# Start of a four-layer kernel: loads reordered, ternary weights made by ScalarE, first geometry kept in SBUF, offset matrices in pieces

**Profile.** How to read it: one execution, slowest core, us unless ns; L and a number is a source line. 1 busy time by engine, 2 the same in 40 slices (tenths; PEclk the granted TensorE clock), 3 DMA queues, 4 the chain that set the end, 5 groups by cost and what they waited for, 6 DMA issues and landing times.

```text
span 2154.9 us, 43565 instructions
## 1 busy us (share of the span) xinstructions
PE 1925.3 (89%) x11400; PEld 1499.2 (70%) x11400; DVE 1741.6 (81%) x8027; ACT 1475.0 (68%) x2591; POOL 1032.0 (48%) x1092
## 2 busy tenths in 40 slices
PE   1445798899999999999999999999999999999986
PEld 1122476678787777878787777787778777887653
DVE  5998988999898898999899989999986555434685
ACT  1145566667867787876588788888778776566654
POOL 1665656766456655566755555645632212111230
PEclk9655699899999999999999999999999999999998
DMA  6246566555657656655555665657576456554560
GB/s 225 90 132 193 185 184 182 177 156 165 184 159 231 200 150 187 180 140 162 162 164 156 200 192 170 180 168 213 142 237 185 144 173 199 158 178 157 171 196 26
DMA packets 310624, 369.17 MB, mean 171 GB/s; under 512 B 127042, under 2 KB 257511, under 8 KB 298988
## 3 DMA queue, kind: packets, MB, share of 16 engines
q1 hardware_dynamic: 279376, 290.73, 45.0%
q0 software_dynamic: 28672, 68.21, 11.3%
q10 hardware_dynamic: 2332, 7.46, 0.9%
HBM read 277.06 MB, written 80.79 MB: 166 GB/s over the span
## 4 chain that ended last, share of the span: by engine, by line
PE 38%; DVE 5%; DMA 4%; POOL 4%; issue 3%; SPq 2%; ACT 1%; DVEq 0%; ACTq 0%; POOLq 0%
PE bank L1708 10%; PE bank L1724 10%; PE bank L1600 4%; PE bank L1606 3%; PE bank L1588 2%; PE bank L1777 2%; PE bank L1798 2%; POOL w_win L1333 2%; PE bank L1594 1%; DMA w_win<-in_windows,w_idx 1%; PE bank L1759 1%; PE bank L1766 1%; DMA moe_y_back<-moe_out_sorted,rows_back 1%; POOL moe_in_sorted L1351 1%; PE bank L1693 1%
## 5 line engine op out<-in xcount | busy, mean ns | idle before, releaser
L1333 POOL DMA_INDIRECT w_win<-in_windows,w_idx x512 | 543.1, 1061 | 445.4 <-DMA w_win<-in_windows,w_idx 174.5
L1708 PE MATMUL bank<-moe_xT,moe_w_tile 128*128 128x256 f32 (+1 forms) x2624 | 574.5, 363 | 5.4 <-ACT moe_xT L1492 3.6
L1724 PE MATMUL bank<-moe_w,moe_hidden_T 128*128 x2336 | 565.5, 383 | 5.3 <-ACT moe_hidden_T L1509 3.0
L1708 PEld LDWEIGHTS bank<-moe_xT,moe_w_tile 128*128 128x128 f32 x2624 | 457.5, 193 | 71.1 <-issue 9.8
L925 DVE TENSOR_TENSOR w_prod<-w_win,w_hat 128x36 f32<-128x36 f32 x4096 | 492.8, 214 | 17.4 <-issue 12.1
L1724 PEld LDWEIGHTS bank<-moe_w,moe_hidden_T 128*128 128x128 f32 x2336 | 427.8, 191 | 67.0 <-issue 13.8
L1509 ACT ACTIVATE moe_hidden_T<-bank,moe_b 128x256 f32<-128x256 f32 (+1 forms) x656 | 257.8, 446 | 164.4 <-PE bank L1708 159.3
L1365 POOL DMA_INDIRECT moe_y_back<-moe_out_sorted,rows_back x128 | 130.8, 1022 | 272.3 <-DVE rows_back L1177 166.7
L1351 POOL DMA_INDIRECT moe_in_sorted<-c,rows x128 | 142.8, 1115 | 104.3 <-issue 46.5
L1509 ACT ACT_TABLE_LOAD x102 | 130.9, 1283 | 34.7 <-PE bank L1708 32.9
L1251 DVE SCALAR_TENSOR_TENSOR hidden_back<-bank,back_stats,hidden_back 128x512 f32<-128x512 f32 x112 | 83.2, 743 | 70.0 <-ACT hidden_back L1550 69.3
(11 more groups left out here) (306 smaller groups left out, 3689.2 us busy)
## 6 DMA issues: line engine op xcount, KB each, us to landing
moe_w_tile<-in_moe_w SPq DMA_DIRECT2D x82, 1024.0 KB
L_cond_W<-in_L_cond_W SPq DMA_DIRECT2D x112, 256.0 KB
adapters<-in_adapter SPq DMA_DIRECT2D x128, 192.5 KB
moe_out_sorted<-zero_row SPq DMA_DIRECT2D x18, 1024.0 KB
gamma_beta<-in_gamma_beta SPq DMA_DIRECT2D x128, 128.0 KB
moe_x<-moe_in_sorted SPq DMA_DIRECT2D x64, 256.0 KB
moe_out_sorted<-moe_y SPq DMA_DIRECT2D x64, 256.0 KB
x_front<-in_x SPq DMA_DIRECT2D x32, 256.0 KB
```

What stands on the lines that cost most here:

```text
L1333: gp.indirect_dma_start(out=V[:, g_ * WLEN:(g_ + 1) * WLEN], out_offset=None, in_=t["windows"], in_offset=bass.IndirectOffsetOnAxis(ap=idx ...
L1708: last = te.matmul((H0, H1)[r % 2][:, (f % FPU) * TILE:(f % FPU) * TILE + width(n)], W1[n % 3][:, d * F + f * P:d * F + (f + 1) * P], XT[: ...
L1724: last = te.matmul(Y[:, u * D:(u + 1) * D], hT[:, (f % (2 * FPU)) * TILE + u * P:(f % (2 * FPU)) * TILE + (u + 1) * P], ap(moe2, weight + ...
```

**Starting point.**

| | before |
|---|---|
| median of 3 runs | 2167.25 us (2160.93 to 2174.77) |
| the profiled execution | 2157.03 us, span 2154.9 us |
| PE, TensorE matmul | 1925.3 us busy (89%) |
| DVE, VectorE | 1741.6 us (81%) |
| ACT, ScalarE | 1475.0 us (68%) |
| POOL, GpSimd | 1032.0 us (48%) |

**Computes.**

```python
# 1: each image is rotated and shifted (bilinear, zero outside), then a ternary feed-forward
x = x + bitlinear(gelu(bitlinear(warp(x, shift, angle), w1, b1)), w2, b2)
# 2: attention pooling by a mask per image, then 4 experts of 256 -> 1024 -> 256, the best 2 of them per row
h = pool(x)
x = x + sum(gate[k] * (expert_k(h) - c[k] + c.sum()) for k in top2)     # c[e] = gelu(b1[e]) @ w2[e] + b2[e]
# 3: adapter and layer norm by a language id, then a filter in the frequency domain
x = x + real(ifft(fft(adapter(x)) @ w_freq)) + bias
# 4: a matrix by a category id, then a gated ternary feed-forward
x = x + bitlinear3(silu(bitlinear3(h4, w_gate)) * bitlinear3(h4, w_up), w_down),  h4 = x @ W[cat] + b[cat]

def weight_quant(w):                       # all five ternary weights, 1024 x 256 each
    scale = 1.0 / clip(mean(abs(w)), 1e-5)
    return clip(round(w * scale), -1, 1) / scale
```

**Modification.**

- The first three loads (angles and shifts, constants of the warp, the angle column) go out alone on ScalarE's queue; SyncE issues all others once those have landed, the first two raw weights behind `const`, the frequency matrices last. The 4 MB of `moe_w2` are loaded in the second block.
- The first block no longer waits for its four writes to DRAM (`s_put`); SyncE waits for them at the start of the second block, in front of the first reads. The first quad's indices and fractions are copied inside SBUF (`idx0`, `fr0`) and not read back. GpSimd's wait for all constants moves to its first front.
- The ternary weights: VectorE's sum of absolute values and three passes over the raw weight become three ScalarE activations (Abs with accumulation; Identity with scale and the rounding constant as bias; Sign). VectorE keeps the mean and the reciprocal.
- The filter matrix and the offset rows get a thread of their own, `offsets` (letter o), its 32 matmuls on `moe_w2` in four pieces of eight.
- `ORDER` is new for all engines.

Lines that only pass names on, and nearly all of `ORDER`, are cut.

```diff
--- before.py
+++ after.py
@@ -124,7 +124,8 @@
...
 SCAT, BACK = ("a_sc0", "a_sc1"), ("m_back0", "m_back1")
-NLD = 16 * (13 + 4)
+NLD = 16 * (10 + 4)
+NLATE = 16 * 3
 VIRT = 2 * EXP
...
@@ -182,89 +183,89 @@
...
     "vector":
-        "iiicciiiiwiiwwiwiwiwiwwiiwwiwiwiwiwiiwwwiwiwiwiwiiwwwiwiwiwiwiwwwwwwwwcwwwwfwfwfwfwiwfwwwwwiiwwiwiwfwwwfwwfwfwfw"
...
+        "ioiciiiwwwwwwwwwwwwwwcwwwwwwwwwwwwwwwwiiwwwwwwwwwwwfcfwifwiffwwwwwwowwwwwwoowiwiwwowfwowfwwwfwfwfffcwfwwwfwwfwfw"
...
     "tensor":
-        "iiiiiiiiiifffffffffaafafffaaaafaffffaafafffaaaafaffffaafafffaaaaeffaefeefefeaeafeeafeefefeaeaeaeafeefaeefeefefea"
...
+        "iioooiooiooiofffffffffaafafffaaaaffafffaafafffaaafafafffaafafffaaaafefafeefefeaefafefaeefeeefaeafeafeaefaeefeeae"
...
@@ -388,53 +392,55 @@
...
         dI, dJ = sb("w_shift_i", 2 * GI), sb("w_shift_j", 2 * GJ)
-        s_v, s_trig, s_sin, s_set, s_w, s_geo, s_out = [
-            sem("p_" + n) for n in ("dve_steps", "trig", "sin", "ones", "warp_ld", "geometry", "geometry_out")]
+        s_v, s_pos, s_sin, s_w = [sem("p_" + n) for n in ("dve_steps", "angles_then_positions", "sin", "warp_ld")]
         block = ctx.enter_context(nc.Block())
...
                  (moeb1, "moe_b1"), (router, "router"), (brB, "router_bias"), (b1B, "L0_b1"), (b2B, "L0_b2"),
-                 (fbB, "freq_bias"), (attW, "att_W1"), (attb, "att_b1"), (attv, "att_v"), (dft, "dft"), (wf, "freq_w"),
-                 (moe2, "moe_w2")]
+                 (fbB, "freq_bias"), (attW, "att_W1"), (attb, "att_b1"), (attv, "att_v")]
         TR = 2 * B + 2
...
         def _(sp):
-            for i in range(2):
-                sp.dma_start(raw[i][:, :], t[BITW[i]]).then_inc(s_raw[i], 16)
-            sp.wait_ge(s_geo, 1)
-            sp.dma_start(frD, fr[:, :]).then_inc(s_out, 16)
+            sp.wait_ge(s_w, 48)
+            n = 0
+            for dst, name in small:
+                src = t[name].partition_broadcast(P) if name in ROWS else t[name]
+                sp.dma_start(dst[:, :], src).then_inc(s_ld, 16)
+                n += 16
+                if name == "const":
+                    for i in range(2):
+                        sp.dma_start(raw[i][:, :], t[BITW[i]]).then_inc(s_raw[i], 16)
+            sp.dma_start(ids[0:1, :], t["ids"]).then_inc(s_ld, 16)
+            sp.dma_start(b2e[0:EXP, :], t["moe_b2"]).then_inc(s_ld, 16)
+            sp.dma_start(sel[0:EXP, :], t["sum_column"]).then_inc(s_ld, 16)
+            sp.dma_start(pick[0:5, :], t["offset_picks"]).then_inc(s_ld, 16)
+            n += 64
+            assert n == NLD
+            sp.dma_start(dft[:, :], t["dft"]).then_inc(s_late, 16)
+            sp.dma_start(wf[:, :], t["freq_w"]).then_inc(s_late, 16)
+            sp.wait_ge(s_pos, 2)
             sp.dma_start(fdD.rearrange("(c b x) -> b c x", c=2, b=B),
-                         fd[:, :].rearrange("p (c x) -> p c x", c=2)).then_inc(s_out, 16)
-            sp.dma_start(idxD, idx[:, :]).then_inc(s_out, 16)
-            sp.dma_start(offD.rearrange("o (b x) -> (o b) x", b=B), woff[:, :]).then_inc(s_out, 16)
-            sp.wait_ge(s_out, 64)
+                         fd[:, :].rearrange("p (c x) -> p c x", c=2)).then_inc(s_put, 16)
+            sp.dma_start(offD.rearrange("o (b x) -> (o b) x", b=B), woff[:, :]).then_inc(s_put, 16)
+            sp.dma_start(frD, fr[:, :]).then_inc(s_put, 16)
+            sp.dma_start(idxD, idx[:, :]).then_inc(s_put, 16)
...
             act.dma_start(pcol[:, :], t["warp_prm"][0:B].rearrange("(b o) -> b o", o=1)).then_inc(s_w, 16)
-            n = 0
-            for dst, name in small:
-                src = t[name].partition_broadcast(P) if name in ROWS else t[name]
-                act.dma_start(dst[:, :], src).then_inc(s_ld, 16)
-                n += 16
-            act.dma_start(ids[0:1, :], t["ids"]).then_inc(s_ld, 16)
-            act.dma_start(b2e[0:EXP, :], t["moe_b2"]).then_inc(s_ld, 16)
-            act.dma_start(sel[0:EXP, :], t["sum_column"]).then_inc(s_ld, 16)
-            act.dma_start(pick[0:5, :], t["offset_picks"]).then_inc(s_ld, 16)
-            n += 64
-            assert n == NLD
-            act.wait_ge(s_trig, 1)
+            act.wait_ge(s_pos, 1)
             nc.scalar.activation(trig[:, 2 * TR:3 * TR], trig[:, 0:TR], ACT.Sin).then_inc(s_sin, 1)
...
             ch = Chain(dve, s_v)
-            v.memset(ones[:, :], 1.0).then_inc(s_set, 1)
-            v.memset(nhalf[:, :], -0.5).then_inc(s_set, 1)
-            v.memset(hmag[:, :], HMAGIC).then_inc(s_set, 1)
-            dve.wait_ge(s_set, 3)
+            v.memset(ones[:, :], 1.0)
+            v.memset(nhalf[:, :], -0.5)
+            v.memset(magic[:, 0:1], MAGIC)
+            v.memset(magic[:, 1:2], -MAGIC)
+            ch.link(v.memset(hmag[:, :], HMAGIC))
...
@@ -484,6 +490,8 @@
...
                                     ap(gfl, 0, [[NG, B], [1, NG]]), ap(wcst, W_BASE, [[1, B], [0, NG]]), ALU.add))
+            v.tensor_copy(idx0[:, :], idx[:, 0:QI * NG])
+            v.tensor_copy(ap(fr0, 0, [[QI * NG, 2], [1, QI * NG]]), ap(fr, 0, [[B * NG, 2], [1, QI * NG]]))
             cols = lambda tile, n: ap(tile, 0, [[n, 2], [1, n]])
...
@@ -499,7 +507,7 @@
...
             ch.link(v.tensor_scalar(woff[:, :], low[:, 0:PX], 4.0, wcst[:, W_AT:W_AT + 1], ALU.mult, ALU.add))
-            dve.sem_inc(s_geo, 1)
+            dve.sem_inc(s_pos, 1)
...
@@ -565,6 +573,7 @@
...
         ZR = sb("zero_row", D)
+        magic = sb("magic_columns", 2)
...
@@ -678,12 +687,14 @@
...
                         sp.wait_ge(s_win[a], 8 * NG * (q - 1))
-                sp.dma_start(fr[par][:, :].rearrange("p (c g) -> p c g", c=2),
-                             frD.rearrange("p (c g) -> p c g", c=2)[:, :, bass.ds(q * QI * NG, QI * NG)]).then_inc(s_geo[par], 16)
+                if q:
+                    sp.dma_start(fr[par][:, :].rearrange("p (c g) -> p c g", c=2),
+                                 frD.rearrange("p (c g) -> p c g", c=2)[:, :, bass.ds(q * QI * NG, QI * NG)]).then_inc(s_geo[par], 16)
                 for c in range(2):
...
                                  fdD[bass.ds(q * QI * PX + c * B * PX, QI * PX)].partition_broadcast(P)).then_inc(s_geo[par], 16)
-                sp.dma_start(idx[par][:, :], idxD[:, bass.ds(q * QI * NG, QI * NG)]).then_inc(s_idx[par], 16)
+                if q:
+                    sp.dma_start(idx[par][:, :], idxD[:, bass.ds(q * QI * NG, QI * NG)]).then_inc(s_idx[par], 16)
...
@@ -849,15 +860,18 @@
...
+                yield
+                sp.dma_start(moe2[:, :], t["moe_w2"]).then_inc(s_late, 16)
                 for i in range(2, len(BITW)):
...
+            sp.wait_ge(s_put, 64)
+            load_geometry(0, 0)
+            load_offsets(0, 0)
             sp.wait_ge(s_ld, NLD)
             sp.wait_ge(E["mk0"], 2)
-            load_geometry(0, 0)
-            load_offsets(0, 0)
             q_ = range(NQ)
...
@@ -878,7 +892,7 @@
...
                 after(dve, E["hat"], 2 * q)
-                dve.wait_ge(s_geo[par], 24 * (q - par) + 48)
+                dve.wait_ge(s_geo[par], 24 * (q - par) + (48 if par else 32))
                 four = [[IPX, QI], [NG, PX], [1, NG]]
...
@@ -1269,33 +1283,29 @@
...
                 yield
-                v.tensor_copy(idb[:, :], ident).then_inc(E["i_id"], 1)
+                v.tensor_copy(idb[:, :], ident).then_inc(E["i_set"], 1)
+                for i in range(len(BITW)):
+                    yield
+                    dve.wait_ge(E["i_mats"], i + 1)
+                    yield from ch.spaced(v.tensor_scalar(wmean[:, i:i + 1], B2[:, 4 * i:4 * i + 1], 1.0 / (D * F), 1e-5, ALU.mult, ALU.max))
+                    v.reciprocal(wscale[:, i:i + 1], wmean[:, i:i + 1]).then_inc(E["i_set"], 1)
+
+            def offsets(_):
+
                 yield
...
                 v.tensor_copy(ap(gb5, 4, [[5, EXP * NFB]]), gb[:, :]).then_inc(E["i_gbc"], 1)
-                for i, name in enumerate(BITW):
-                    r = raw[i % 2]
-                    yield
-                    dve.wait_ge(s_raw[i % 2], 16 * (i // 2 + 1))
-                    v.tensor_reduce(wsum[:, i:i + 1], r[:, :], AX.X, ALU.add, apply_absolute_value=True).then_inc(E["i_sum"], 1)
-                    yield
-                    dve.wait_ge(E["i_mats"], i + 1)
-                    yield from ch.spaced(v.tensor_scalar(wmean[:, i:i + 1], B2[:, 4 * i:4 * i + 1], 1.0 / (D * F), 1e-5, ALU.mult, ALU.max))
-                    yield from ch.spaced(v.reciprocal(wscale[:, i:i + 1], wmean[:, i:i + 1]))
-                    yield from ch.spaced(v.tensor_scalar(r[:, :], r[:, :], wscale[:, i:i + 1], MAGIC, ALU.mult, ALU.add))
-                    yield from ch.spaced(v.tensor_scalar(r[:, :], r[:, :], MAGIC, -1.0, ALU.subtract, ALU.max))
-                    v.tensor_scalar(wq[name][:, :], r[:, :], 1.0, None, ALU.min, saturate=False).then_inc(E["i_q"], 1)
-                yield
-                dve.wait_ge(E["i_mats"], len(BITW) + 1)
+                yield
+                dve.wait_ge(E["i_off"], 1)
```

(86 more changed lines are left out.)

149 lines of the change are left out of this document (76 added, 73 removed).

**Predicted.** VectorE was taken to bound the kernel up to the first expert matmul at 249.2 us, TensorE from 300 us with unchanged work. 2167 - 12 - 25 = 2130, with 2 us allowed 2132 us; 8 in 10 between 2110 and 2155.

**After the run.** The kernel now needs 1.3% less time.

The new kernel takes 2136.52 us (median of 4 runs, 2126.07 to 2143.88), the kernel before beside it 2164.09 us: the ratio is 0.9873, 95% interval 0.9845 to 0.9901, so about 27.6 us or 1.3% faster. Measured again, it gave 2132.39 us and 0.9864 (0.9833 to 0.9895). The profiled execution took 2133.7 us, its span is 2131.9 us.

The account below looks back on a forecast made before the run.

Parts of the forecast that it names:

- the start: Before the first gather: angles first in the queue and indices straight from SBUF, gather 15 us earlier, 12 us counted.
- the ternary weights on ScalarE: Up to the first expert matmul: twenty passes, 29.79 us, leave VectorE for ScalarE; perhaps 25 us come back.
- order and pieces: Filter and offset work in pieces costs TensorE nothing while it idles in the first stage: counted zero.
- 2 us lost later: Allowance for later spots where another engine ends the wait: 2 us added to 2130 us.
- The forecast's reason: Between 60 and 249 us VectorE is the limit, busy 173.13 of 189 us; ScalarE is busy only 74.66.
- this collision: At the first gathers: the 4 MB expert load now runs beside them, so 12 us counted instead of 15.
- The way to a slower kernel that was named: After 300 us: new order adds 70 us to TensorE's 82.5 us idle, about 2200 us; slower by over 1%: 0.05.

**Why the prediction was right, and where its sum was not.**

The forecast was 2132 us, from 12 us for the start, 25 us for the ternary weights on ScalarE, nothing for order and pieces, and 2 us lost later. The kernel took 2136.5 us, within the range of 2110 to 2155 us. The gain was 27.6 us where 35 us were forecast; that the time came out only 4.5 us off is in part luck, since the kernel before took 2164.1 us in the comparison and not the 2167 us that the sum began with.

**The main cause of the gain is that ScalarE makes the ternary weights.** With the new order and the old start, moving them from VectorE to ScalarE took the kernel from 2162.05 to 2137.83 us, 24 us, and its ratio to the kernel before from 0.9998 to 0.9868; the whole change has 0.9873. The forecast's reason holds too. Up to the first expert matmul VectorE is busy 91 to 92% of the time in the kernel before, in the new one and in these two, and the end of that stage moved by 24 us when 20 us of VectorE work left it. ScalarE had room: 18 of the 30 us that it got fall into this stage, and it was busy 93.93 of 167 us there. One detail was missed. Of the 29.8 us on the raw weights about 12, those of the first two, had been free beside the old start, because VectorE was waiting for its first windows anyway; the saving came from the other 18 us and from 4 us of waits that went with them.

**The step that failed is the start's term, 12 us for the first gather going out 15 us earlier.** The first gather did move by 17.0 us. But with ScalarE making the weights, the kernel with the old start took 2137.83 and 2133.56 us, against 2136.52 and 2132.39 us with the new one: 0 to 6 us by the ratios. Most of the lead is lost to the 4 MB expert matrix, which the new start loads together with the first windows and the old one had loaded before them. One gather was waited for from 31.79 to 42.35 us, and the lead over the old start fell from 16.8 us at the first gather to 5.8 us when the first four images were warped. With that load moved behind those windows these images were warped at 69.9 and not 78.3 us, so 8.4 us of the 11 us lost are the load's. The forecast had named this collision and charged 3 us for it and for the rereading of the shift fractions together.

A later start isn't hidden by something else: 10.1 us and 20.3 us of extra passes in the preparation cost 8.7 and 19.4 us at the end. So of the start's lead some 6 us were there to be had with ScalarE making the weights; whether all of that reaches the end was not settled.

**The sum was too large, and whether its terms add is open.** With VectorE making the weights the new start is worth 0.73% (10 us by the medians, 16 us by the ratios), with ScalarE making them 0 to 6 us; and beside the new start the ternary weights are worth 11 to 20 us and not 24. At the first expert matmul, however, the start is worth 8.4 and 6 us, the ternary weights 24 and 19 to 22 us: there the two add nearly, and the ternary weights are the larger part either way. The difference at the end, an estimated 13 us give or take 10, is hardly clear of the noise.

**Order and pieces: right, nothing.** With the new order and the divided offset work alone the kernel took 2162.05 us, ratio 0.9998 (0.9973 to 1.0023). The way to a slower kernel that was named, more TensorE idle time behind 300 us, did not come: 81.0 us against 82.5 us.

**A version that beats the new kernel was not found.** Moving the expert load behind the first windows gained 8.4 us when the first four images were warped and lost 17 us behind that. Half of the loss lies where the matmuls that need the load now stand between the steps of the fronts on TensorE, whose order is fixed: between 120 and 145 us VectorE fell to 13.04 busy us of 25 (21.44 in the new kernel). Loading it in the preparation, before the first gather, held up the writes of the geometry, and VectorE waited 11.3 us for what is reread of them. With the load behind the fourth raw weight, in the preparation, and behind the windows the kernel took 2133.8, 2134.6 and 2133.3 us, the new kernel 2132.4 and 2136.5 us. So it is shown that the load takes the lead at the first four images, and not that the end would come earlier without it.

**What to carry to other kernels.**

Work taken from the engine that limits a stage came back nearly one for one here, but only the part that did not already lie in a wait: look up what the engine does right before its first wait ends. An earlier start is worth what is left of it at the next point where all inputs must be there, so follow the lead through three or four instants of the trace, and see which transfer now meets the first requests. A load moved out of the way takes its consumers with it; if their engine runs in a fixed order, count what they then hold up.

**What the runs showed of the hardware.**

- ScalarE needs 1895 to 1911 ns for the absolute sum of 128 x 2048 floats and 187 to 191 ns to read the accumulator, 2081 to 2100 ns with bias and scale from columns, 1987 to 2004 ns with a bias column: 30.00 us for five weights. VectorE needed 2.28, 1.29, 1.21 and 1.22 us a weight, 29.79 us for five. The instructions on the raw weights in the kernel after (ns least/median/most, first and last start):

```profile
L1587 ACT ACTIVATE raw<-raw,magic_columns,weight_scales x5: 2081/2097/2100, 34.2 to 95.1; 128x2048 f32<-128x2048 f32 x5
...
L1582 ACT ACTIVATE L_w_ternary<-raw x2: 1895/1903/1911, 23.0 to 24.9; 128x2048 fp8e4<-128x2048 f32 x2
L1582 ACT ACTIVATION_READ_ACCUMULATOR L_w_ternary<-raw x2: 187/188/188, 24.8 to 26.7; 128x1 f32 x2
```

  The Trainium skill, "ScalarE: Activation LUTs", in "What ACT_TABLE_LOAD costs", gives about 1990 ns for 2048 columns with a bias column and some 93 ns for each further column operand; this trace has 1988 and 2097 ns, which agrees for the first, and is 109 ns and not 93 for the second.

- A bulk load slows small gathers from another queue. A gather was waited for until 10.6 us behind its issue while 4 MB landed in 16.2 us; with the same load elsewhere, the same gather, issued at 30.88 us, was waited for until 35.58 us, 4.7 us behind it. The Trainium skill, "DMA: Bandwidth & Descriptors", in "Queues, rings and completion order", says that each DMA engine takes turns between its queues, a packet at a time. The gathers were in fact slowed and not shut out, but no run here shows the turns themselves.

- It slows what follows on its own queue too. SyncE took 7.09 us to issue two small reads behind the load, and 1.07 us for the same two with the load elsewhere; four writes that landed in 1.5 to 3.4 us without it took 11.1 to 13.2 us behind it.

- VectorE started at 4.43 us with the three loads of the angles (265.5 KB) alone, and at 10.37 us, in one run, with the others beside them: 6 us from traffic alone.

- TensorE's granted clock differed with its work. Between 120 and 145 us it was 0.50 (1.2 GHz) in the new kernel, with TensorE busy 14.85 of 25 us, and 0.98 (2.4 GHz nearly throughout) with the expert load and the offset matmuls moved, where it was busy 22.58 us. In that kernel a piece of eight offset matmuls, sixteen records, took 5.36 us at 117 us, where the granted clock was 0.67, and 3.62 us from 124 us on, where it was 1.00.
